# Three large GpSimd instructions in place of twelve small ones, in a later place of each step, with ScalarE's order changed to match

## The chip, the core and the metric

The kernel runs on one core of a Trainium2 chip. Its engines are TensorE (matrix products, results in PSUM), VectorE, ScalarE and GpSimd (elementwise work; in the profile DVE, ACT and POOL), and SyncE (SP), whose queue issues all DMA transfers. Each engine works through its own instructions in order, and they wait for each other by semaphores. The metric is the time of one execution on the device, in microseconds. The median of three runs before is 868.62 us (866.61 to 869.22).

## The reference

Sixteen graphs with 512 nodes and 256 features go through two blocks. The first normalizes, applies ReLU, runs two hypergraph convolutions over the incidence `H = (adj != 0)` with a LayerNorm between them, and adds its inputs. The second is an attention-like diffusion over `adj * exp(leaky_relu(...))` with three terms.

```python
h = jnp.maximum(_layernorm(x, axis=-1), 0.0)
x = x + _L0_gnn_ref(h, adj, ...)     # hypergraph_conv, relu, layer_norm, hypergraph_conv, + h
h = jnp.maximum(_layernorm(x, axis=-1), 0.0)
x = x + _L1_gnn_ref(h, adj, ...)
# _L1: Xw = X @ Wv + bv; e = leaky_relu(sj + si + ab); A_exp = A * exp(e); rows divided by their sums
#      H = sum_k Xk @ Wk[k] + bk[k], with Xk+1 = transition @ Xk; relu(H)
```

## The kernel before

The work is a software pipeline over the batch of 16 graphs. `run_steps` runs every engine through the steps k = -1, 0, 1, then a hardware loop over pairs of steps (2 to 13), then 14 to 17. In step k an engine does the middle part of graph k (`s.here`), the attention part of graph k-1 (`s.prev`), the last product of graph k-2 (`s.prev2`), and the first part of graph k+1 (`s.next`). A graph has four tiles of 128 nodes (`TI = 4`). `wait(engine, semaphore, at(s, ahead, tile))` waits until a tile of graph k+ahead is done.

All float32 values that TensorE multiplies exactly are split in two parts: `x_hi`, a rounded copy in the fp32r format, and `x_lo`, the rest. So each product comes as two or three matmuls, and for each there is a copy (mostly on ScalarE) and a subtraction (on VectorE or GpSimd).

TensorE's order in a step is: `u` (incidence by `part_a`), the first two `v` tiles, `z`, transposes of `xl`, the other `v` tiles, `y2` (products with `wk_hi`, `wk_lo`), `y10` tile 0, transposes of `si`, `y10` tile 1, transposes of `r_sb`, `y10` tiles 2 and 3, then `y` (`part_a` and `part_b` by `w2_hi`, `w2_lo`; here called the products `y`), `p`, `g`, the products of `h_hi` and `h_lo` for the next graph, and `o`. The results alternate between the PSUM tensors `ps0` and `ps1`, with four banks each. Tile t of `y` goes to bank t+1 of `ps1`, the one where tile t of `y10` was, so it waits for ScalarE's copy of that (`y10_out`, L576, semaphore `ac_y10`). It also waits for VectorE's `part_b` (`lo_of_nt`, L1097).

VectorE's order around there is fixed: `mult_a(0)` (`e_sb` times `adjt_sb`, L1104), `lo_of_nt(0)`, `mult_a(1)`, `lo_of_nt(1)`, `lo_of_a(0)` (`a_lo`, L1110), `mult_a(2)`, `lo_of_nt(2)`, `lo_of_a(1)`, `mult_a(3)`, `lo_of_nt(3)`, `lo_of_a(2)`, `lo_of_a(3)`, and then `sums(1)` (`hw`, L891), which releases a half of the next adjacency load.

GpSimd's part: `rs_of_x` and `rs_r` (a power of -1/2 for the norms), `skip = xin + b2_row` (L384), `h_parts` (per tile: `skip += h_f` L364, `h_hi` L367, `h_lo` L370), the output additions `x1 += y10` (L397, L408), `y10 += bk_row` (L415, which first waits for VectorE's last `a_lo`, semaphore `dv_alo`), `part_b` of `g` (L419) and `p_lo` (L424). In step 1 there is also `wk_lo` (L389), once, which TensorE needs for the first `y2`.

ScalarE's part: `x_of` makes `xl`, `h_of` makes `h_f` of the next graph, `relu`, `xt_of`, `relu_v`, `y2_of`, then a long stretch of `y10_out`, `spread`, `exp`, `nt_hi` (L581), `hi_of_a` (`a_hi`, L586) and `eps_of_rows` (`er`, L566).

## Time and profile before

| | us |
|---|---|
| median of three runs | 868.62 (866.61 to 869.22) |
| the profiled execution | 866.61 |
| its span | 864.5 |
| TensorE busy (matmuls) | 837.8, 97% |
| VectorE busy | 634.6, 73% |
| ScalarE busy | 474.9, 55% |
| GpSimd busy | 420.4, 49% |

The busy shares of the page are averages over the span. The timeline lists the instructions of an engine in order of time: its start, its duration, its line and tiles, and in brackets the idle time before it with what ended it. Neighbours of one kind are merged in one row with their count, and their durations then run from the first start to the last end. An instruction's duration contains some 0.1 us in which the next one has already started.

### The profile page before, as it was taken

The numbers are of one execution on the slowest core, as the hardware profiler recorded it, in microseconds if no ns is written. First come the engines' busy times: TensorE is split into PE (matmuls) and PEld (weight loads), VectorE is DVE, ScalarE is ACT, GpSimd is POOL, SyncE is SP. The second block draws the span as 40 slices with busy tenths as digits, with TensorE's granted clock in tenths as the row PEclk, the third lists the DMA queues.
The fourth block names the chain that finished last, engine by engine and source line by source line (L and its number), as shares of the span: only waits on it lengthen the run. The fifth ranks groups of instructions, "written<-read, shape, count | busy, mean of one in ns | idle before, by whom it ended". The sixth has DMA issues, their size and how long they took to land.

```text
span 864.5 us, 16769 instructions
## 1 busy us (share of the span) xinstructions
PE 837.8 (97%) x5876; PEld 773.2 (89%) x5876; DVE 634.6 (73%) x1726; ACT 474.9 (55%) x1001; POOL 420.4 (49%) x587
## 2 busy tenths in 40 slices
PE   7996999999999999999999999999999999999998
PEld 7784998989899898999989898998989999898887
DVE  6776586877858687785868778586877858686645
ACT  3344648366564836656483665648366564835643
POOL 5567154472735447173544727354471735442211
PEclk9998999999999999999999999999999999999999
DMA  8140111304021130402113040211304021020000
GB/s 284 46 135 25 39 73 50 110 14 147 0 92 65 49 109 10 148 0 87 71 49 109 13 145 0 94 64 49 109 10 148 0 89 69 26 74 19 7 25 25
DMA packets 39807, 57.83 MB, mean 67 GB/s; under 512 B 2528, under 2 KB 20960, under 8 KB 39776
## 3 DMA queue, kind: packets, MB, share of 16 engines
q1 hardware_dynamic: 39776, 57.42, 19.7%
q8 instruction: 18, 0.29, 0.1%
q14 instruction: 13, 0.11, 0.0%
HBM read 49.03 MB, written 8.39 MB: 66 GB/s over the span
## 4 chain that ended last, share of the span: by engine, by line
PE 66%; ACT 14%; DVE 11%; issue 4%; POOL 4%; DMA 1%; SPq 0%; DVEq 0%; ACTq 0%; POOLq 0%
PE ps L647 64%; ACT e_sb L553 5%; DVE part_b L1097 3%; POOL part_b L419 3%; ACT e_sb L559 2%; ACT part_a L581 2%; DVE e_sb L1104 2%; DVE a_lo L1110 2%; ACT p_hi L630 2%; PE ps L744 2%; DVE st_x L883 1%; ACT y L576 1%; ACT a_hi L586 1%; ACT part_b L634 1%; DVE hw L891 1%
## 5 line engine op out<-in xcount | busy, mean ns | idle before, releaser
L647 PE MATMUL ps<-w_hi,part_b 128*128 128x256 f32 (+1 forms) x512 | 155.3, 338 | 2.6 <-DVE part_b L910 2.6
L415 POOL TENSOR_TENSOR y<-y,bk_row 128x256 f32<-128x256 f32 x64 | 50.0, 811 | 190.2 <-DVE a_lo L1110 190.2
L647 PEld LDWEIGHTS ps<-w_hi,part_b 128*128 128x128 f32 x512 | 96.2, 188 | 14.7 <-DVE part_b L910 3.6
L419 POOL TENSOR_TENSOR part_b<-xl,part_b 128x256 fp32r<-128x256 f32 x60 | 57.2, 982 | 106.2 <-ACT part_b L634 106.2
L647 PE MATMUL ps<-wk_hi,xt_hi 128*128 128x258 f32 (+1 forms) x256 | 90.0, 352 | 7.9 <-POOL wk_lo L389 6.8
L630 ACT ACTIVATE p_hi<-y 128x256 fp32r<-128x256 f32 x64 | 25.6, 418 | 115.1 <-DVE y L1161 115.1
L647 PE MATMUL ps<-wk_hi,xt_lo 128*128 128x258 f32 (+1 forms) x256 | 87.3, 341 | 0.0
L647 PE MATMUL ps<-wk_lo,xt_hi 128*128 128x258 f32 (+1 forms) x256 | 87.2, 341 | 0.0
L647 PE MATMUL ps<-w_hi,part_a 128*128 128x256 f32 x256 | 76.4, 299 | 4.4 <-DVE part_b L1097 2.4
L1104 DVE TENSOR_TENSOR e_sb<-e_sb,adjt_sb 128x512 f32<-128x512 f32 x64 | 43.9, 685 | 43.7 <-ACT e_sb L559 43.7
L647 PE MATMUL ps<-w_lo,part_a 128*128 128x256 f32 x256 | 72.0, 281 | 0.0
L1097 DVE TENSOR_TENSOR part_b<-ps,part_a 128x512 fp32r<-128x512 f32 x64 | 43.7, 686 | 35.6 <-ACT part_a L581 35.6
L460 ACT ACTIVATE part_b<-ps 128x512 fp32r<-128x512 f32 x32 | 19.2, 599 | 91.0 <-PE ps L647 91.0
L647 PE MATMUL ps<-part_b,inct 128*128 128x256 f32 x512 | 66.4, 283 | 2.4 <-DVE part_b L1207 1.1
L647 PEld LDWEIGHTS ps<-part_b,inct 128*128 128x128 f32 x512 | 62.1, 188 | 5.4 <-POOL part_b L419 3.9
L647 PE MATMUL ps<-p_hi,a_hi 128*128 128x256 f32 x256 | 64.7, 286 | 0.6 <-DVE x L1243 0.6
L647 PE MATMUL ps<-inct,part_a 128*128 128x512 f32 x256 | 62.9, 397 | 1.9 <-DVE part_a L1222 1.9
L647 PE MATMUL ps<-y_lo,a_hi 128*128 128x256 f32 x256 | 63.8, 281 | 0.0
L647 PE MATMUL ps<-y_hi,a_hi 128*128 128x258 f32 x256 | 63.7, 282 | 0.0
L647 PE MATMUL ps<-p_lo,a_hi 128*128 128x256 f32 x256 | 63.3, 281 | 0.0
L647 PE MATMUL ps<-h_hi,inc 128*128 128x258 f32 x256 | 61.8, 282 | 1.6 <-DVE h_lo L1143 1.6
L647 PE MATMUL ps<-part_a,inc 128*128 128x256 f32 x512 | 62.6, 279 | 0.4 <-DVE part_a L1132 0.4
(138 smaller groups left out, 2524.9 us busy)
## 6 DMA issues: line engine op xcount, KB each, us to landing
adjt_sb<-in_adj_t SPq DMA_DIRECT2D x16, 1024.0 KB, 5.7
adj_sb<-in_adj SPq DMA_DIRECT2D x31, 512.0 KB, 3.4
xin<-in_x SPq DMA_DIRECT2D x15, 512.0 KB, 4.3
out_dram<-x SPq DMA_DIRECT2D x15, 512.0 KB, 3.2
w_row<-in_adj SPq DMA_DIRECT2D x16, 256.0 KB, 3.6
e_sb<-in_w_t SPq DMA_DIRECT2D x2, 512.0 KB, 9.8
y<-in_wk SPq DMA_DIRECT2D x3, 256.0 KB, 9.0
xin<-in_x SPq DMA_DIRECT2D x4, 128.0 KB, 2.1
```

The source lines that it names most:

```text
L415: pool.tensor_tensor(y10[:, t, D:], y10[:, t, D:], bk_row[:, :], ALU.add).then_inc(po_y0, 1)
L419: pool.tensor_tensor(part_b[:, t, D:], g_f[:, t, :], f32(part_b[:, t, 0:D]), ALU.subtract).then_inc(po_glo, 1)
L460: act.activation(part_b[:, d, :], ps0[:, d, :], ACT.Copy).then_inc(ac_u, 2)
L553: act.activation(e_sb[:, t, :], ps1[:, 0, :], ACT.Abs, bias=sj[:, bank:bank + 1]).then_inc(ac_abs, 1)
L559: act.activation(e_sb[:, t, :], e_sb[:, t, :], ACT.Exp, bias=sj_mid[:, bank:bank + 1], scale=ARM).then_inc(ac_exp, 1)
L581: act.activation(part_a[:, t, :], ps0[:, t, :], ACT.Copy).then_inc(ac_nt, 1)
L630: act.activation(p_hi[:, t, :], y10[:, t, 0:D], ACT.Copy).then_inc(ac_p, 1)
L647: return pe.matmul(dst, stationary, moving, start=first, stop=last, skip_group_check=True)
L744: last = pe.transpose(ps0[:, t, col(2 * j + d)], xl[:, 2 * t + j, col(d)], ident[:, :])
L1097: dve.tensor_tensor(part_b[:, t, :], ps0[:, t, :], f32(part_a[:, t, :]), ALU.subtract).then_inc(dv_ntlo, 1)
L1104: dve.tensor_tensor(e_sb[:, t, :], e_sb[:, t, :], adjt_sb[:, o, t, :], ALU.mult).then_inc(dv_a, 1)
L1110: dve.tensor_tensor(a_lo[:, t, :], e_sb[:, t, :], f32(a_hi[:, t, :]), ALU.subtract).then_inc(dv_alo, 1)
```

## The change

`h_parts` is removed from GpSimd. Its work is done by three instructions over all four tiles: `h_hi`, `h_lo` and then `skip`, in that order. They stand behind the last `x1` addition of the step, and wait for all four tiles of `h_f`. In step 1 this is also behind `wk_lo`. The `y10` additions lose their wait for `dv_alo`. On ScalarE the four `h_of` move from between the `relu` of graph k to behind `relu_v` and between the `y2_of`; `relu(0)` moves ahead of two `x_of`; and in the long stretch `hi_of_a(1)`, `nt_hi(2)`, `nt_hi(3)`, `hi_of_a(2)` and `er` now come ahead of `y10_out(2)` and `y10_out(3)`. The instructions of TensorE and VectorE are the same, in the same order.

```diff
--- before.py
+++ after.py
@@ -354,22 +354,6 @@
                 pool.tensor_tensor(rs_x[:, lo_t:hi_t], v_x[:, lo_t:hi_t], minus_half[:, lo_t:hi_t],
                                    ALU.pow).then_inc(po_rsx, 4)
 
-            def h_parts(s):
-                o = 1 - s.par
-                if s.next:
-                    wait(pool, pe_m, at(s, 0))
-                    for t in range(TI):
-                        wait(pool, ac_hf, at(s, 1, t))
-                        wait(pool, po_xb, at(s, 1, t))
-                        pool.tensor_tensor(skip[:, o, t, :], skip[:, o, t, :], h_f[:, t, :],
-                                           ALU.add).then_inc(po_skip, 1)
-                        if s.k != -1:
-                            pool.tensor_scalar(h_hi[:, t, 0:D], h_f[:, t, :], 1.0, 0.0, ALU.mult,
-                                               ALU.add).then_inc(h_hi_made, 1)
-                            wait(pool, h_hi_made, at(s, 1, t))
-                            pool.tensor_tensor(h_lo[:, t, :], h_f[:, t, :], f32(h_hi[:, t, 0:D]),
-                                               ALU.subtract).then_inc(h_lo_made, 1)
-
             def step(s):
                 q, o = s.par, 1 - s.par
                 if s.k != 0 and (s.next or s.prev):
@@ -382,8 +366,6 @@
                         if s.k == -1:
                             pool.wait_ge(ld_x0[c], 16)
                         pool.tensor_tensor(skip[:, o, c, :], xin[:, c, :], b2_row[:, :], ALU.add).then_inc(po_xb, 1)
-                if s.k != 0:
-                    h_parts(s)
                 if s.k == 1:
                     pool.wait_ge(su_wkhi, 1)
                     pool.tensor_tensor(wk_lo[:, :, :], wk_f, f32(wk_hi[:, :, :]), ALU.subtract).then_inc(su_wklo, 1)
@@ -402,14 +384,25 @@
                     pool.tensor_tensor(rs_r[:, :], v_r[:, :], minus_half[:, 0:TI], ALU.pow).then_inc(po_rsr, 4)
                 if s.k == 0:
                     rs_of_x(s)
+                if s.next:
+                    wait(pool, pe_m, at(s, 0))
+                    wait(pool, ac_hf, at(s, 1))
                 if s.prev2 and s.prev:
                     for t in range(TI - 1, TI):
                         wait(pool, ac_v, at(s, -2, t))
                         pool.tensor_tensor(x1[:, q, t, :], y10[:, t, D:], x1[:, q, t, :], ALU.add).then_inc(po_out, 1)
-                if s.k == 0:
-                    h_parts(s)
+                if s.next and s.k != -1:
+
+                    pool.tensor_scalar(h_hi[:, :, 0:D], h_f[:, :, :], 1.0, 0.0, ALU.mult,
+                                       ALU.add).then_inc(h_hi_made, 4)
+                    wait(pool, h_hi_made, at(s, 1))
+                    pool.tensor_tensor(h_lo[:, :, :], h_f[:, :, :], f32(h_hi[:, :, 0:D]),
+                                       ALU.subtract).then_inc(h_lo_made, 4)
+                if s.next:
+
+                    wait(pool, po_xb, at(s, 1))
+                    pool.tensor_tensor(skip[:, o], skip[:, o], h_f[:, :, :], ALU.add).then_inc(po_skip, 4)
                 if s.prev:
-                    wait(pool, dv_alo, at(s, -1))
                     for t in range(TI):
                         wait(pool, ac_y10, at(s, -1, t))
                         pool.tensor_tensor(y10[:, t, D:], y10[:, t, D:], bk_row[:, :], ALU.add).then_inc(po_y0, 1)
@@ -484,7 +477,6 @@
                         if t == 0:
                             wait(act, dv_nbx, at(s, 1))
                             wait(act, po_skip, at(s, 0))
-                            wait(act, h_lo_made, at(s, 0))
                         if s.k == -1:
                             act.activation(h_hi[:, t, 0:D], xin[:, t, :], ACT.Relu, bias=nb_x[:, t:t + 1],
                                            scale=rs_x[:, t:t + 1]).then_inc(h_hi_made, 1)
@@ -503,16 +495,10 @@
 
                 x_of(0)
                 x_of(1)
+                relu(0)
                 x_of(2)
                 x_of(3)
-                if s.k != 0:
-                    h_of(0)
-                relu(0)
-                if s.k != 0:
-                    h_of(1)
                 relu(1)
-                if s.k != 0:
-                    h_of(2)
                 relu(2)
                 xt_of(0)
                 relu(3)
@@ -528,16 +514,21 @@
                                    ACT.Copy).then_inc(su_wk, 1)
                     act.wait_ge(su_c, 1)
                     act.activation(c_e[:, :], ps1[:, 2, 1:2], ACT.Identity, bias=c_e[:, :]).then_inc(su_c, 1)
-                if s.k != 0:
-                    h_of(3)
                 relu_v(0)
                 relu_v(1)
+                if s.k != 0:
+                    h_of(0)
+                    h_of(1)
                 y2_of(0)
+                if s.k != 0:
+                    h_of(2)
                 y2_of(1)
                 relu_v(2)
                 y2_of(2)
                 relu_v(3)
                 y2_of(3)
+                if s.k != 0:
+                    h_of(3)
                 if s.k == -1:
                     act.wait_ge(ld_w1, 16)
                     act.activation(w1_hi[:, :, :], w1_f, ACT.Copy).then_inc(su_w1hi, 1)
@@ -598,18 +589,17 @@
                 hi_of_a(0)
                 nt_hi(1)
                 exp(3)
+                hi_of_a(1)
                 nt_hi(2)
-                hi_of_a(1)
-                if s.here:
-                    y10_out(2)
                 nt_hi(3)
                 hi_of_a(2)
-                if s.here:
-                    y10_out(3)
                 eps_of_rows()
                 if s.k == 0:
                     for t in range(TI):
                         h_of(t)
+                if s.here:
+                    y10_out(2)
+                    y10_out(3)
                 hi_of_a(3)
                 if not s.here:
                     y10_out(2)
```

GpSimd in step 1, where `wk_lo` is made (before, then after; `b2_row` is the bias added to the inputs):

```order
L354 TENSOR_TENSOR rs_x<-v_x,minus_half 128x8
L384 TENSOR_TENSOR skip<-xin,b2_row 128x256 x4
L364 TENSOR_TENSOR skip<-skip,h_f 128x256
L367 TENSOR_SCALAR h_hi<-h_f 128x256
L370 TENSOR_TENSOR h_lo<-h_f,h_hi 128x256
...
L389 TENSOR_TENSOR wk_lo<-y10,wk_hi 128x1540
L400 TENSOR_SCALAR v_r<-mv_r 128x4
```

```order
L354 TENSOR_TENSOR rs_x<-v_x,minus_half 128x8
L368 TENSOR_TENSOR skip<-xin,b2_row 128x256 x4
L371 TENSOR_TENSOR wk_lo<-y10,wk_hi 128x1540
L382 TENSOR_SCALAR v_r<-mv_r 128x4
L384 TENSOR_TENSOR rs_r<-v_r,minus_half 128x4
L396 TENSOR_SCALAR h_hi<-h_f 128x4x256
L399 TENSOR_TENSOR h_lo<-h_f,h_hi 128x1024
L404 TENSOR_TENSOR skip<-skip,h_f 128x1024
```

`wk_lo` stood behind four rounds of three small instructions, and now stands ahead of the three large ones.

GpSimd in a step of the loop, from the last small `h_lo` or the first `x1` addition on (before, then after; the rows of L72 compute values of semaphores):

```order
L370 TENSOR_TENSOR h_lo<-h_f,h_hi 128x256
L72 REGISTER_ALU
L397 TENSOR_TENSOR x1<-y10,x1 128x256
...
L400 TENSOR_SCALAR v_r<-mv_r 128x4
L402 TENSOR_TENSOR rs_r<-v_r,minus_half 128x4
L72 REGISTER_ALU
L408 TENSOR_TENSOR x1<-y10,x1 128x256
L72 REGISTER_ALU
L415 TENSOR_TENSOR y10<-y10,bk_row 128x256
```

```order
L379 TENSOR_TENSOR x1<-y10,x1 128x256
L72 REGISTER_ALU
L382 TENSOR_SCALAR v_r<-mv_r 128x4
L384 TENSOR_TENSOR rs_r<-v_r,minus_half 128x4
L72 REGISTER_ALU
L393 TENSOR_TENSOR x1<-y10,x1 128x256
L396 TENSOR_SCALAR h_hi<-h_f 128x4x256
L399 TENSOR_TENSOR h_lo<-h_f,h_hi 128x1024
L404 TENSOR_TENSOR skip<-skip,h_f 128x1024
L72 REGISTER_ALU
L408 TENSOR_TENSOR y10<-y10,bk_row 128x256
```

Three large instructions stand between the last `x1` addition and the first `y10` addition, where there was only a wait.

ScalarE in a step of the loop, in the stretch in which `part_a` (for the products `y`) and `a_hi` are made (before, then after):

```order
L559 ACTIVATE e_sb<-e_sb,sj_mid 128x512
L581 ACTIVATE part_a<-ps0 128x512
L586 ACTIVATE a_hi<-e_sb 128x512
L576 ACTIVATE y10<-ps1 128x512
L581 ACTIVATE part_a<-ps0 128x512
L586 ACTIVATE a_hi<-e_sb 128x512
L576 ACTIVATE y10<-ps1 128x512
L566 ACTIVATE er<-si,ln_eps 128x2 x2
L586 ACTIVATE a_hi<-e_sb 128x512
```

```order
L550 ACTIVATE e_sb<-e_sb,sj_mid 128x512
L577 ACTIVATE a_hi<-e_sb 128x512
L572 ACTIVATE part_a<-ps0 128x512 x2
L577 ACTIVATE a_hi<-e_sb 128x512
L557 ACTIVATE er<-si,ln_eps 128x2 x2
L567 ACTIVATE y10<-ps1 128x512 x2
L577 ACTIVATE a_hi<-e_sb 128x512
```

The copies `y10(2)` and `y10(3)` stood one behind each of two `a_hi`, and now stand together behind the third `a_hi` and `er`.

## Rows read from the trace of the kernel before

**Rows 1.** The page, busy us with share of the span and instructions.

```profile
PE 837.8 (97%) x5876; PEld 773.2 (89%) x5876; DVE 634.6 (73%) x1726; ACT 474.9 (55%) x1001; POOL 420.4 (49%) x587
```

**Rows 2.** Timeline of TensorE in step 1: start, us, instruction, idle before.

```profile
85.52 0.58 PE L647 MATMUL ps<-wk_hi,xt_hi 128*128 128x258 f32 x1 [6.83 <-POOL wk_lo L389]
...
91.37 0.60 PE L788 MATMUL ps<-ident,si 128*128 128x128 f32 x4
```

**Rows 3.** Timeline of GpSimd in step 1.

```profile
70.56 3.29 POOL L384 TENSOR_TENSOR skip<-xin,b_row 128x256 f32<-128x256 f32 x4
...
82.29 3.17 POOL L389 TENSOR_TENSOR wk_lo<-y,wk_hi 128x1540 fp32r<-128x1540 f32 x1
```

**Rows 4.** Busy by window: length, PE, PEld, DVE, ACT, POOL, granted clock, DMA share, GB/s.

```profile
75.00:90.00 15.00, 8.18 (x46) 7.35 (x45) 7.17 (x17) 5.84 (x12) 10.59 (x14) 0.77 0.12 36
```

**Rows 5.** Timeline of TensorE in a steady step: `y2`, `si`, the products `y`, `p`.

```profile
439.76 0.28 PE L647 MATMUL ps<-wk_hi,xt_hi 128*128 128x258 f32 x1
...
444.03 0.60 PE L788 MATMUL ps<-ident,si 128*128 128x128 f32 x4
...
450.40 0.28 PE L647 MATMUL ps<-w_hi,part_a 128*128 128x256 f32 x1
...
451.83 0.37 PE L647 MATMUL ps<-w_hi,part_a 128*128 128x256 f32 x1
...
453.69 0.38 PE L647 MATMUL ps<-w_hi,part_a 128*128 128x256 f32 x1 [0.18 <-DVE part_b L1097]
...
456.95 0.28 PE L647 MATMUL ps<-y_hi,a_hi 128*128 128x258 f32 x1
```

**Rows 6.** Timeline of VectorE in the same step.

```profile
446.71 0.69 DVE L1104 TENSOR_TENSOR e_sb<-e_sb,adjt_sb 128x512 f32<-128x512 f32 x1 [2.71 <-ACT e_sb L559]
...
450.06 0.68 DVE L1104 TENSOR_TENSOR e_sb<-e_sb,adjt_sb 128x512 f32<-128x512 f32 x1
451.07 0.69 DVE L1097 TENSOR_TENSOR part_b<-ps,part_a 128x512 fp32r<-128x512 f32 x1 [0.32 <-ACT part_a L581]
...
456.48 0.68 DVE L891 SCALAR_TENSOR_TENSOR hw<-adj_sb,w_row 128x512 f32<-128x512 f32 x1
```

**Rows 7.** Timeline of ScalarE in the same step.

```profile
444.31 0.60 ACT L576 ACTIVATE y<-ps 128x512 f32<-128x512 f32 x1 [1.09 <-PE ps L647]
...
451.96 0.68 ACT L586 ACTIVATE a_hi<-e_sb 128x512 fp32r<-128x512 f32 x1
452.49 0.65 ACT L576 ACTIVATE y<-ps 128x512 f32<-128x512 f32 x1
...
454.44 0.56 ACT L566 ACTIVATE er<-si,ln_eps 128x2 f32<-128x2 f32 x2
```

**Rows 8.** Timeline of GpSimd in the same step.

```profile
442.97 0.19 POOL L400 TENSOR_SCALAR v_r<-mv_r 128x4 f32<-128x4 f32 x1
...
444.31 0.73 POOL L408 TENSOR_TENSOR x<-y,x 128x256 f32<-128x256 f32 x1
456.72 1.04 POOL L415 TENSOR_TENSOR y<-y,bk_row 128x256 f32<-128x256 f32 x1 [11.68 <-DVE a_lo L1110]
```

**Rows 9.** Timeline of VectorE in step 1.

```profile
79.12 0.68 DVE L930 TENSOR_TENSOR xt_lo<-ps,xt_hi 128x512 fp32r<-128x512 f32 x1
```

**Rows 10.** Instructions of tile `h_f`: min/median/max ns, first and last start.

```profile
L367 POOL TENSOR_SCALAR h_hi<-h_f x60: 398/406/418, 48.4 to 742.0; 128x256 fp32r<-128x256 f32 x60
...
L1143 DVE TENSOR_TENSOR h_lo<-h_f,h_hi x4: 412/940/946, 13.0 to 15.6; 128x256 fp32r<-128x256 f32 x4
```

**Rows 11.** Timeline of GpSimd at the kernel's start.

```profile
16.57 2.39 POOL L430 TENSOR_TENSOR w_lo<-e_sb,w_hi 128x1024 fp32r<-128x1024 f32 x1 [1.18 <-ACT w_hi L543]
```

**Rows 12.** Timeline of VectorE at the kernel's start.

```profile
16.64 2.86 DVE L891 SCALAR_TENSOR_TENSOR hw<-adj_sb,w_row 128x512 f32<-128x512 f32 x1
```

**Rows 13.** Timeline of VectorE in the steady step, behind the dense stretch.

```profile
457.09 1.65 DVE L1132 SCALAR_TENSOR_TENSOR part_a<-ps,rs_r,part_a 128x256 fp32r<-128x256 f32 x4
460.66 0.76 DVE L904 TENSOR_SCALAR inc<-adj_sb 128x512 fp32r<-128x512 f32 x2 [1.92 <-DMA adj_sb<-in_adj]
```

## The prediction

> **What bounds the kernel now.** I read the page first: TensorE is busy for 97% of the span [rows 1], so a change is worth what it does to TensorE's own gaps; VectorE, ScalarE and GpSimd count only where TensorE waits for them. Then the timeline of TensorE, step by step, for those gaps. Two places matter.
>
> The first is a single one. In step 1 TensorE stands idle for 6.83 us before the first product with `wk_hi`, and the releaser is GpSimd's `wk_lo` [rows 2]. That is one 3.17 us instruction which GpSimd reaches only at 82.29, because its twelve `h_parts` instructions stand ahead of it; GpSimd had finished the additions before those at 73.85 [rows 3]. The stall has an aftermath: the window around it has a granted clock of 0.77 [rows 4], and the way from the first product behind it to the transposes of `si` takes 91.37 - 85.52 = 5.85 us, where the same 30 matmuls of a later step take 444.03 - 439.76 = 4.27 us [rows 2, 5].
>
> The second repeats. A steady step is 50.4 us, with TensorE almost closed. Its one soft spot is the products `y` (12 matmuls for each of four tiles, from 450.40 to 456.95 [rows 5]). A tile of them takes 451.83 - 450.40 = 1.43 us, four would take 5.72, they take 6.55: 0.83 us is waiting, for VectorE's `part_b` (`lo_of_nt`). There VectorE is dense: nine instructions from 451.07 to 456.48, one every 0.60 us, with no idle time [rows 6], and ScalarE has none either [rows 7]. GpSimd is idle in that stretch, from the end of its last `x1` addition at 445.04 until 456.72, where `dv_alo` lets it go on [rows 8]. So the change must be judged by what it puts on GpSimd and ScalarE between 445 and 457.
>
> **What goes: the stall of step 1.** `h_parts` now stands behind `wk_lo`. `wk_hi` exists long before, so `wk_lo` runs at 73.85 to 77.0. What is late next is VectorE's `xt_lo`, done at 79.12 + 0.68 = 79.80 [rows 9]; the products start at about 79.87 instead of 85.52: 5.65 us. The remaining idle time is 1.2 us instead of 6.83, after which I expect full clock, so the slow stretch goes too: 5.85 - 4.27 = 1.58. **Gain: 7.2 us, once.**
>
> **What moves on ScalarE, first half.** The four `h_f` go behind `relu_v` and between the `y2_hi` copies, and two `x_of` behind `relu(0)`. Each takes under 0.6 us and lands in a gap in which ScalarE waits for TensorE; the last one falls into the 1.09 us ahead of the `y10` copy at 444.31 [rows 7] and ends at about 443.7. TensorE reads `h_lo` only behind the products `p`, which start at 456.95, and the products `g`. Nothing on the path: 0. If it failed to fit, each `y2` copy would be late by up to 0.5 us. The load of `xin` waits for `h_f`, but on SyncE's queue it stands behind the output store, which waits for the last `x1` addition until 445.04: 0.
>
> **What moves on GpSimd.** Twelve instructions of 0.4 to 0.75 us that ran between 431 and 441 become three: `h_hi`, `h_lo` and `skip` over all four tiles, and they start behind the last `x1` addition, at 444.31 + 0.70 = 445.01. No row shows `h_hi` in this size. Four times the 406 ns of the small one [rows 10] is the upper bound, 1.62. The small one and a tiny one of 4 elements (0.19 [rows 8]) give 0.85 ns per element and 0.19 fixed, so 1.06; I take that, since it is the only slope there is. For the two-input ones the row `w_lo`, 128x1024, says 2.39 [rows 11]; four small ones at 0.70, the distance of two such starts, would be 2.8, the upper bound. So `h_hi` 445.01 to 446.07 and `h_lo` 446.15 to 448.54.
>
> **What that does to VectorE.** VectorE's `hw` issued at 16.64 beside the 2.39 us `w_lo` took 2.86 us where the same instruction takes 0.68 at 456.48: it ended 0.5 us behind GpSimd's, so it did not run until that one was over [rows 6, 11, 12]. `h_lo` on VectorE shows 940 ns at the median beside GpSimd's additions and 412 alone [rows 10]. But the four `y_lo` at 457.09, of which one input is PSUM, keep their 0.41 us each beside GpSimd's additions [rows 13]. So a VectorE instruction with both inputs in SBUF waits for the whole GpSimd instruction, and one with a PSUM input does not. Of VectorE's dense stretch, `e_sb` (L1104) and `a_lo` (L1110) are of the first sort, `part_b` (L1097) of the second. The two engines take turns: the one that has waited goes next.
>
> The Trainium skill (SBUF — State Buffer, section "SBUF: two separate sides") calls the port pair that VectorE and GpSimd share an exclusive lock for the whole instruction, and names two SBUF inputs as a case of it. By that rule the time comes out as below; were it not to hold for the new instructions, the first rival's 862 to 867 would come.
>
> The schedule of one steady step, on these terms:
> - `e_sb(0)`, ready at 446.71, waits for `h_lo` until 448.45 and ends at 449.1. `part_b(0)` follows only one slot ahead of `e_sb(1)`, at 449.45, for ScalarE's sake: no loss yet. `skip` waited for `e_sb(0)` and holds from 449.0 for 2.2 us, to 451.2.
> - `e_sb(1)`, due at 450.06, gets through at 451.2 and leaves VectorE free at 451.8, where it was 450.66. `part_b(1)` starts at 451.75 instead of 451.07: tile 1 of `y` starts at 452.5, 0.67 late.
> - The waiting `dv_alo` that held GpSimd's `y10` additions is gone. The first two follow at once, each holding for 0.54 us; one of them delays `e_sb(2)`: `a_lo(0)` 452.35, `e_sb(2)` 453.45 to 454.05, `part_b(2)` to 454.7.
> - ScalarE: in the old order the copy `y10(2)` stood ahead of `a_hi(2)`, at 452.49 [rows 7]. It now stands behind `a_hi(2)`, which needs `e_sb(2)`, and behind the two `er` (0.37): `a_hi(2)` 454.15, `er` one slot of 0.52 later at 454.67, `y10(2)` 455.05 to 455.70. Tile 2 of `y` overwrites that bank of PSUM and waits for the copy: it starts at 455.77 instead of 453.69, 2.08 late.
> - Tile 3 has its inputs by then: 457.20, and the products `p` start at 458.63 instead of 456.95. **TensorE is 1.68 us late.**
> - VectorE's last `a_lo` ends at about 458.2 instead of 456.48 (one more addition between). The adjacency load is issued behind the `hw` after it and its landing decides VectorE's next work (1.92 us idle at 460.66 [rows 13]); it shifts by the same 1.7. So nothing downstream gives the delay back.
>
> Steps 2 to 14 have all of this: 13 x 1.7 = 22.1 us. Step 1 has no `x1` addition ahead, so the big instructions run 1.25 us earlier, `skip` is out at 450.0 and mainly the late `y10(2)` remains: 0.7. Step 15 makes no `h` parts but has the new ScalarE order: 0.5. In the last steps nothing else moves. At the start, the additions of step -1 become one 2.39 us instruction, beside VectorE work of the same kind; it may cost or give up to 2 us, and I take 0.
>
> **Sum.** The profiled execution took 866.61 us (span 864.5), which is the lowest of the three; the median is 2.0 above. 866.6 - 7.2 + 22.1 + 0.7 + 0.5 = 882.7; I add 1 for the profiled run being the low one: **883.7 us**. With the bounds: the same walk with 1.3 per step instead of 1.7 (`skip` out 0.3 earlier) gives 877.5. With `h_hi` 1.62 and the others 2.8, `h_lo` starts only behind `e_sb(0)`, `skip` holds until 452.5, `y10(2)` comes at 457.1, and a step loses 3.1: 13 x 3.1 = 40, 901 us.
>
> **Rivals.**
> - *The big GpSimd instructions hold nobody up.* Then VectorE is where it was and only ScalarE's order counts: `y10(2)` at 453.86 to 454.5, tile 2 0.8 late and `p` 0.5 late, of which later waits take some. 14 x 0.2 to 0.5, less 7.2: 862 to 867. Against it: [rows 10 to 12]. For it: those are instructions at the kernel's start. 11%.
> - *The lock holds, but less is lost*, since the waits fall so that `e_sb(1)` slips in ahead of `skip`, or a later wait gives back half: 0.5 to 0.9 per step, 868 to 876. 10%.
> - *The upper durations hold*, and each step loses about 3 us: 893 to 902. For it: the 3-dimensional pattern of `h_hi`. 15%.
> - *The forecast*, 1.3 to 2.5 per step: 876 to 893. 64%.
> The stall of step 1 goes in all of them. That it does not (another input late) would add 5 us to each; in no row is there a candidate.
>
> **How the numbers follow.** The range takes in the forecast, most of the second rival and a part of the third: 872 to 896. Under 0.3% (2.6 us) a difference can't be told from none. Faster by more: 0.09 (most of the first rival). Within: 0.06. Slower by more: 0.85, of which the condition is that a 2.4 us GpSimd instruction is under way when `e_sb(0)` or `e_sb(1)` is due.
>
> **What would show it.** In the profile after: no wait for `wk_lo` above 0.1 us, and a granted clock of 1.00 around 80 us. `e_sb` rows of 1.5 to 2.6 us where [rows 6] have 0.68 and 0.69. TensorE waits in front of the `y` products, released by ScalarE's `y10` copy and VectorE's `part_b`, 1 to 2 us in each step, and steps of 52.1 us. If the `e_sb` rows still read 0.68, the first rival is right; if steps are over 53 us, the third.

## The result and the profile after

The changed kernel takes 888.9 us (median of four runs, 888.4 to 889.81) against 868.89 for the kernel before on the same chip: 1.0238 times, 95% interval 1.0218 to 1.0257. It is slower by 20.0 us; 883.7 was forecast, 14.8 more than the median before. The profiled execution took 890.62 us, its span is 888.8.

The page of the changed kernel, busy us with share and instructions ([rows 1]):

```profile
PE 838.6 (94%) x5876; PEld 774.4 (87%) x5876; DVE 687.6 (77%) x1726; ACT 476.6 (54%) x1001; POOL 420.2 (47%) x449
```

TensorE's work is the same; its share fell because it waits more. VectorE executes the same 1726 instructions, but shows 53 us more of "busy": `e_sb` 89.4 us instead of 43.9 and `a_lo` 50.6 instead of 42.4. That is waiting inside instructions, as the rows below show. The view of waits of the changed kernel says for whom TensorE stands (us in total, times, longest):

```profile
PE ps L637 <- ACT y L567: 23.4, 15, 1.7
PE ps L637 <- DVE part_b L1087: 9.1, 14, 1.1
PE ps L637 <- DVE part_a L1212: 4.0, 1, 4.0
...
PE ps L637 <- DVE xt_lo L920: 1.3, 1, 1.3
```

The 6.83 us for `wk_lo` [rows 2] is gone, and two waits of each step have come: 15 for ScalarE's `y10` copy (L567) and 14 for VectorE's `part_b` (L1087). 32.5 us of waiting stand there; before, the same view has 2.4 us for `part_b` (L1097) and none for the copy.

The same steady step as in [rows 5 to 8] begins at 433.8 in this trace (423.9 before), so 9.9 us are to be taken off when a start is compared. VectorE's dense stretch ([rows 6]):

```profile
456.66 2.42 DVE L1094 TENSOR_TENSOR e_sb<-e_sb,adjt_sb 128x512 f32<-128x512 f32 x1 [2.71 <-ACT e_sb L550]
459.41 0.69 DVE L1087 TENSOR_TENSOR part_b<-ps,part_a 128x512 fp32r<-128x512 f32 x1 [0.34 <-ACT part_a L572]
460.02 1.88 DVE L1094 TENSOR_TENSOR e_sb<-e_sb,adjt_sb 128x512 f32<-128x512 f32 x1
461.83 0.68 DVE L1087 TENSOR_TENSOR part_b<-ps,part_a 128x512 fp32r<-128x512 f32 x1
462.43 0.68 DVE L1100 TENSOR_TENSOR a_lo<-e_sb,a_hi 128x512 fp32r<-128x512 f32 x1
463.03 1.23 DVE L1094 TENSOR_TENSOR e_sb<-e_sb,adjt_sb 128x512 f32<-128x512 f32 x1
...
466.58 1.82 DVE L1100 TENSOR_TENSOR a_lo<-e_sb,a_hi 128x512 fp32r<-128x512 f32 x2
468.32 0.68 DVE L881 SCALAR_TENSOR_TENSOR hw<-adj_sb,w_row 128x512 f32<-128x512 f32 x1
```

GpSimd in the same stretch ([rows 8]):

```profile
455.13 1.05 POOL L396 TENSOR_SCALAR h_hi<-h_f 128x1024 fp32r<-128x1024 f32 x1
456.33 2.20 POOL L399 TENSOR_TENSOR h_lo<-h_f,h_hi 128x1024 fp32r<-128x1024 f32 x1
458.49 2.87 POOL L404 TENSOR_TENSOR skip<-skip,h_f 128x1024 f32<-128x1024 f32 x1
461.32 2.38 POOL L408 TENSOR_TENSOR y<-y,bk_row 128x256 f32<-128x256 f32 x2
465.85 2.00 POOL L408 TENSOR_TENSOR y<-y,bk_row 128x256 f32<-128x256 f32 x2 [2.15 <-ACT y L567]
```

Read the two side by side. `e_sb(0)` begins at 456.66 under `h_lo` (456.33 to 458.53) and ends at 459.08, 0.55 behind it. `e_sb(1)` begins at 460.02 under `skip` (to 461.36) and ends at 461.90. `e_sb(2)` and the last `a_lo` each meet a `y10` addition and take 1.23 instead of 0.68. Each `part_b`, with its PSUM input, keeps its 0.68. `skip` in its turn waited for `e_sb(0)`: its 2.87 are 2.40 in experiment 9, where no VectorE instruction holds it. The Trainium skill (SBUF — State Buffer, section "SBUF: two separate sides") has the shared port pair as a lock that whoever starts first holds for the whole instruction; the trace agrees in all four places where VectorE waits.

TensorE's products `y` of that step ([rows 5]):

```profile
460.35 0.28 PE L637 MATMUL ps<-w_hi,part_a 128*128 128x256 f32 x1
...
462.56 0.39 PE L637 MATMUL ps<-w_hi,part_a 128*128 128x256 f32 x1 [0.62 <-DVE part_b L1087]
...
465.82 0.39 PE L637 MATMUL ps<-w_hi,part_a 128*128 128x256 f32 x1 [1.57 <-ACT y L567]
...
468.80 0.28 PE L637 MATMUL ps<-y_hi,a_hi 128*128 128x258 f32 x1
```

`p` starts 35.0 us after the step's first product, against 33.05 before (456.95 - 423.9): 1.95 late. The ScalarE side of it ([rows 7]):

```profile
464.29 0.63 ACT L577 ACTIVATE a_hi<-e_sb 128x512 fp32r<-128x512 f32 x1 [0.74 <-DVE e_sb L1094]
464.83 0.47 ACT L557 ACTIVATE er<-si,ln_eps 128x2 f32<-128x2 f32 x2
465.20 1.06 ACT L567 ACTIVATE y<-ps 128x512 f32<-128x512 f32 x2
```

The sizes that no row of before showed, from the view of tile `h_f` of the changed kernel (min/median/max ns; [rows 10]):

```profile
L404 POOL TENSOR_TENSOR skip<-skip,h_f x16: 2383/2865/2872, 14.2 to 772.7; 128x1024 f32<-128x1024 f32 x16
L396 POOL TENSOR_SCALAR h_hi<-h_f x15: 1047/1048/1291, 51.5 to 769.3; 128x1024 fp32r<-128x1024 f32 x15
L399 POOL TENSOR_TENSOR h_lo<-h_f,h_hi x15: 2192/2196/2198, 53.0 to 770.5; 128x1024 fp32r<-128x1024 f32 x15
```

The kernel's start and step 1 of the changed kernel, TensorE, then VectorE (start alone), then GpSimd ([rows 2, 3, 11, 12]):

```profile
22.70 6.25 PE L637 MATMUL ps<-inct,part_a 128*128 128x512 f32 x16 [3.97 <-DVE part_a L1212]
...
75.62 1.05 PE L637 MATMUL ps<-w_hi,part_b 128*128 128x512 f32 x2
...
79.23 0.63 PE L637 MATMUL ps<-w_hi,part_b 128*128 128x512 f32 x2
...
83.85 0.36 PE L637 MATMUL ps<-wk_hi,xt_hi 128*128 128x258 f32 x1 [1.25 <-DVE xt_lo L920]
```

```profile
14.46 2.88 DVE L881 SCALAR_TENSOR_TENSOR hw<-adj_sb,w_row 128x512 f32<-128x512 f32 x1
...
17.39 2.73 DVE L881 SCALAR_TENSOR_TENSOR hw<-adj_sb,w_row 128x512 f32<-128x512 f32 x1
```

```profile
14.21 2.58 POOL L404 TENSOR_TENSOR skip<-skip,h_f 128x1024 f32<-128x1024 f32 x1 [1.81 <-ACT h_f L483]
16.76 2.82 POOL L423 TENSOR_TENSOR w_lo<-e_sb,w_hi 128x1024 fp32r<-128x1024 f32 x1
...
76.13 3.21 POOL L371 TENSOR_TENSOR wk_lo<-y,wk_hi 128x1540 fp32r<-128x1540 f32 x1
```

And windows of it (length, PE, PEld, DVE, ACT, POOL, granted clock, DMA share, GB/s; [rows 4]):

```profile
75.00:90.00 15.00, 13.75 (x71) 11.56 (x70) 10.14 (x26) 9.38 (x19) 7.26 (x6) 0.89 0.05 14
20.00:28.00 8.00, 5.29 (x13) 4.22 (x14) 5.94 (x20) 2.38 (x5) 3.86 (x9) 0.57 0.41 111
74.00:79.00 5.00, 4.70 (x14) 3.64 (x15) 3.09 (x9) 2.39 (x5) 5.00 (x4) 0.66 0.00 0
```

The stall of step 1 is gone and the clock behind 79 us is full, but the lower level of TensorE's clock (1.2 of its 2.4 GHz) now stands at two other places: in the `u` products of step 0, behind the idle 3.97 us, and in the `z` products of step 1, where a pair takes 1.05 us instead of 0.63.

Where the 24.3 us between the two spans (864.5 and 888.8) lie, from the starts of the steps (their first `u` product) in both traces:

| stretch | before | after | difference | forecast |
|---|---|---|---|---|
| up to step 0 | 22.1 | 22.7 | +0.6 | 0 |
| step 0 | 44.2 | 45.9 | +1.6 | 0 |
| step 1 | 54.9 | 50.5 | -4.4 | -6.5 |
| steps 2 to 14 | 655.2 | 681.0 | +25.8 | +22.1 |
| from step 15 on | 88.1 | 88.8 | +0.7 | +0.5 |

The first two rows need care. Experiments 2, 3 and 11 below have the start of the kernel before, and step 1 begins in their traces at 67.8, 67.8 and 66.4 us, in that of the kernel before at 66.3. The changed kernel again and experiments 4 to 7 have the start of the change, and step 1 begins at 67.3, 67.5, 68.9, 68.2 and 68.1, in that of the changed kernel above at 68.6. So one pair of traces can be off by more than a microsecond there, and of the +2.2 about 1 is what the means of the two groups (67.1 and 68.1) show.

### The profile page after: what moved, and what is told of

It reads as the page before. It is cut to its first block, busy times and chain, and to the rows that moved or that the text cites. A ratio compares the mean times of both kernels' runs of the same rounds, so it can differ in the third digit from the quotient of the medians.

```text
span 888.8 us, 16585 instructions
## 1 busy us (share of the span) xinstructions
PE 838.6 (94%) x5876; PEld 774.4 (87%) x5876; DVE 687.6 (77%) x1726; ACT 476.6 (54%) x1001; POOL 420.2 (47%) x449
## 4 chain that ended last, share of the span: by engine, by line
PE 59%; ACT 13%; DVE 11%; issue 8%; POOL 5%; SPq 2%; DMA 2%; ACTq 0%; DVEq 0%; POOLq 0%
PE ps L637 57%; ACT e_sb L544 5%; DVE e_sb L1094 4%; POOL part_b L412 3%; DVE part_b L1087 2%; ACT y L567 2%; PE ps L734 1%; ACT e_sb L550 1%; ACT p_hi L620 1%; DVE a_lo L1100 1%; SPq L302 1%; ACT part_b L624 1%; DVE st_x L873 1%; ACT part_a L572 1%; DVE hw L881 1%
## 5 line engine op out<-in xcount | busy, mean ns | idle before, releaser
L1094 DVE TENSOR_TENSOR e_sb<-e_sb,adjt_sb 128x512 f32<-128x512 f32 x64 | 89.4, 1396 | 43.7 <-ACT e_sb L550 43.7
L637 PEld LDWEIGHTS ps<-w_hi,part_b 128*128 128x128 f32 x512 | 97.0, 189 | 15.1 <-DVE part_b L900 3.6
L379 POOL TENSOR_TENSOR x<-y,x 128x256 f32<-128x256 f32 x45 | 32.6, 738 | 142.3 <-ACT y L489 142.3
L408 POOL TENSOR_TENSOR y<-y,bk_row 128x256 f32<-128x256 f32 x64 | 67.5, 1074 | 47.4 <-ACT y L567 47.4
L637 PEld LDWEIGHTS ps<-w_hi,part_a 128*128 128x128 f32 x256 | 48.2, 188 | 39.9 <-issue 17.9
L467 ACT ACTIVATE r_sb<-r_sb 128x512 f32<-128x512 f32 x64 | 40.1, 626 | 61.0 <-DVE r_sb L1016 61.0
L637 PE MATMUL ps<-inct,part_a 128*128 128x512 f32 x256 | 64.7, 406 | 4.0 <-DVE part_a L1212 4.0
```

The costliest lines, as they stand in the source:

```text
L379: pool.tensor_tensor(x1[:, q, t, :], y10[:, t, D:], x1[:, q, t, :], ALU.add).then_inc(po_out, 1)
L408: pool.tensor_tensor(y10[:, t, D:], y10[:, t, D:], bk_row[:, :], ALU.add).then_inc(po_y0, 1)
L467: act.activation(r_sb[:, t, :], r_sb[:, t, :], ACT.Relu).then_inc(ac_relu, 1)
L637: return pe.matmul(dst, stationary, moving, start=first, stop=last, skip_group_check=True)
L1094: dve.tensor_tensor(e_sb[:, t, :], e_sb[:, t, :], adjt_sb[:, o, t, :], ALU.mult).then_inc(dv_a, 1)
```

## The experiments

They ran on three chips: 2 to 5 on one, 7, 8, 10 and 11 on another, 1, 6, 9 and 12 on a third. The kernel before takes 865.9 us (median) on each of the three, where it took 868.9 on that of the result; times are given as ratios to it, with the 95% interval. The times that the texts of experiments 2 to 5 expect were reckoned from the 868.9 and 888.9 of the result, so their differences to these are what can be compared. "Step" is the mean distance of the starts of steps 2 to 15 in the profiled execution. Kernels with the same steady step differ little in it between two of these chips: 49.50 in both experiments 11 and 12, 52.17 in experiment 1 and 52.08 in experiment 10.

**1. The changed kernel again, as the scale**

> The changed kernel once more, on the chip of the experiments, so that their steps can be set against it row by row. Expected: 1.022 to 1.026 times the kernel before, 885 to 888.5 us, the steps 52.0 to 52.3 us; e_sb of chunk 0 to 2 again 2.4, 1.9 and 1.2 us. Should its steps be under 51.8 us, the differences of the experiments to the changed kernel have to be taken smaller by as much.

Measured: 1.0241 (1.0213 to 1.0268), 886.81 us, step 52.17. The four VectorE durations come again (2.43, 1.89, 1.22, last `a_lo` 1.23). The kernel of experiment 2, whose steady steps are those of the kernel before, has 50.17. So a step loses 2.0 us here too, and the rest of the section divides up these 2.0.

**2. The gain alone: `wk_lo` first, nothing else changed**

```diff
+                if s.k == 1:
+                    pool.wait_ge(su_wkhi, 1)
+                    pool.tensor_tensor(wk_lo[:, :, :], wk_f, f32(wk_hi[:, :, :]), ALU.subtract).then_inc(su_wklo, 1)
                 if s.k != 0:
                     h_parts(s)
-                if s.k == 1:
-                    pool.wait_ge(su_wkhi, 1)
-                    pool.tensor_tensor(wk_lo[:, :, :], wk_f, f32(wk_hi[:, :, :]), ALU.subtract).then_inc(su_wklo, 1)
```

> The kernel before, with one thing of the change: in step 1 GpSimd makes wk_lo ahead of its small h parts. Theory (the stall of step 1 is worth 5.6 us of waiting and 1.6 us of half-speed matmuls behind it, and nothing in the loop moves): 862 us, the wait for wk_lo is gone, steps of the loop stay at 50.4 us. Rival (a shorter stall elsewhere in the first steps brings half-speed stretches too, so that part is given back, as the changed kernel's first steps suggest): 864 to 866 us.

Measured: 0.9923 (0.9906 to 0.9939), 859.52 us: 6.3 us less, where 6.9 (862 from 868.9) was expected; the rival of 3 to 5 us is out. Step 1 takes 49.5 us instead of 54.9, and the steady step keeps the starts of its instructions (`e_sb(0)` at 22.86, `p` at 33.10 us of the step, as before). The useful part of the change is these three lines, and it needs none of the rest.

**3. ScalarE's new order of the long stretch alone, in the kernel before**

```diff
-                nt_hi(2)
                 hi_of_a(1)
-                if s.here:
-                    y10_out(2)
+                nt_hi(2)
                 nt_hi(3)
                 hi_of_a(2)
-                if s.here:
-                    y10_out(3)
                 eps_of_rows()
                 if s.k == 0:
                     for t in range(TI):
                         h_of(t)
+                if s.here:
+                    y10_out(2)
+                    y10_out(3)
```

> The kernel before, with only ScalarE's new order in the long stretch (y10(2) and y10(3) behind a_hi(2) and er). Theory: VectorE stays as it was, tile 2 of the products y waits for the copy and starts 0.8 us late, and 0.2 to 0.5 us of it reach the next step: 872 to 876 us. Rival (the order costs only because VectorE is held up, alone it is hidden): 869 us, within 1 us of before.

Measured: 1.0101 (1.0079 to 1.0123), 875.28 us; step 50.71, 0.5 above experiment 2. TensorE waits 15 times for the `y10` copy, 1.1 us at the longest. That is 9.4 us more than before, where at most 7 were expected. The rest of the loss is not in the steady steps: step 1 took 58.2 us, with a granted clock of 0.73 and 0.55 in it; that ScalarE's order did this is not shown. Waits in front of `y` then cost 0.5 of the 2.0 even without a large GpSimd instruction.

```profile
75.00:90.00 15.00, 8.18 (x35) 6.72 (x34) 7.32 (x16) 5.39 (x10) 11.89 (x16) 0.73 0.11 36
90.00:95.00 5.00, 5.00 (x24) 4.82 (x23) 1.69 (x6) 1.53 (x4) 0.00 (x0) 0.55 0.00 0
```

**4. The changed kernel with ScalarE's old order**: `y10_out(2)` again behind `hi_of_a(1)`, `y10_out(3)` again behind `hi_of_a(2)`.

```diff
-                hi_of_a(1)
                 nt_hi(2)
+                hi_of_a(1)
+                if s.here:
+                    y10_out(2)
                 nt_hi(3)
                 hi_of_a(2)
+                if s.here:
+                    y10_out(3)
                 eps_of_rows()
...
-                if s.here:
-                    y10_out(2)
-                    y10_out(3)
```

> The changed kernel with ScalarE's old order in the long stretch. Theory: TensorE's waits for the y10 copy (23.4 us in all) mostly go, but VectorE's hw, and with it the next adjacency load, stays 1.9 us late in every step, so the time moves by only 0 to 4 us: 885 to 889 us. Rival (TensorE's path through the y10 copy is the one that sets the step): 14 times 0.6 us less, 880 us.

Measured: 1.0136 (1.0118 to 1.0155), 878.03 us; step 51.58: 0.59 less, 8.8 us in all, as the rival had it. The first theory, with 0 to 4 us, under which VectorE's late `hw` and the load behind it keep the step long, fell. With the copy out of the way TensorE waits 30 times, all for `part_b`:

```profile
PE ps L638 <- DVE part_b L1088: 19.4, 30, 1.1
```

**5. The changed kernel with the wait for the last `a_lo` put back**

```diff
                 if s.prev:
+                    wait(pool, dv_alo, at(s, -1))
                     for t in range(TI):
                         wait(pool, ac_y10, at(s, -1, t))
```

> The changed kernel with the wait for dv_alo back ahead of GpSimd's y10 additions. Theory (each addition that is under way holds a VectorE instruction with two SBUF inputs for 0.55 us, two of them on the path): steps 1.1 us shorter, 873 to 875 us; e_sb(2) and the last a_lo read 0.68 us again, e_sb(0) and e_sb(1) stay at 2.4 and 1.9 us. Rival (only the large instructions matter): 887 to 889 us.

Measured: 1.0127 (1.011 to 1.0144), 877.22 us; step 51.49, 0.68 less. `e_sb(2)` and the last `a_lo` are back at 0.68, `e_sb(0)` and `e_sb(1)` keep 2.43 and 1.89. The direction and the rows are as the theory said, its 1.1 us per step was too much. The wait that the change dropped was worth 9.6 us: it kept GpSimd's additions out of VectorE's dense stretch.

**6. Both parts taken back together**

```diff
+                    wait(pool, dv_alo, at(s, -1))
...
-                hi_of_a(1)
                 nt_hi(2)
+                hi_of_a(1)
+                if s.here:
+                    y10_out(2)
...
```

(The second part goes on as in experiment 4.)

> The changed kernel with two parts taken back together: ScalarE's old order (as in e3_change_old_scalar_order) and the wait for the last a_lo ahead of the y10 additions (as in e4_change_with_alo_wait). What is left is GpSimd's large h_lo and skip beside the e_sb of chunks 0 and 1. Theory (three causes in a row on the way to p: late e_sb(1), the y10 copies, the y10 additions beside e_sb(2) and the last a_lo; each of the two single edits took about 0.6 us from the step): together they take 0.7 to 1.2 us, step 50.9 to 51.4 us, time 1.004 to 1.012 times the kernel before. Rival (both edits free the same wait): step 51.4 to 51.6 us as with either alone, 1.012 to 1.014.

Measured: 1.0059 (1.0039 to 1.0079), 871.22 us; step 50.97, 1.20 less than the changed kernel; 0.59 and 0.68 add up to 1.27. So the two are nearly independent parts of the 2.0, and the remaining 0.80 is put down to the large `h_lo` and `skip` beside `e_sb(0)` and `e_sb(1)`. VectorE in the steady step of this kernel shows just these two:

```profile
446.57 2.43 DVE L1096 TENSOR_TENSOR e_sb<-e_sb,adjt_sb 128x512 f32<-128x512 f32 x1 [2.71 <-ACT e_sb L551]
...
449.93 1.90 DVE L1096 TENSOR_TENSOR e_sb<-e_sb,adjt_sb 128x512 f32<-128x512 f32 x1
...
452.96 0.68 DVE L1096 TENSOR_TENSOR e_sb<-e_sb,adjt_sb 128x512 f32<-128x512 f32 x1
```

**7. The large `skip` shortened to one tile**

This kernel leaves out the `skip` addition of three of four tiles from step 1 on, so its result is wrong; it is there for its times alone.

```diff
-                    pool.tensor_tensor(skip[:, o], skip[:, o], h_f[:, :, :], ALU.add).then_inc(po_skip, 4)
+                    if s.k not in (-1, 0):
+                        pool.tensor_tensor(skip[:, o, 0, :], skip[:, o, 0, :], h_f[:, 0, :],
+                                           ALU.add).then_inc(po_skip, 4)
+                    else:
+                        pool.tensor_tensor(skip[:, o], skip[:, o], h_f[:, :, :], ALU.add).then_inc(po_skip, 4)
```

> The changed kernel, in which from step 1 on the skip addition is done on tile 0 alone (128x512 instead of 128x2048); the other three tiles' skip additions are left out, so h enters the sum for those tiles differently. Theory (VectorE's additions of two SBUF inputs stand until GpSimd's whole operation is over): h_lo still holds e_sb of chunk 0 for 2.4 us, but e_sb of chunk 1 and 2 and the last a_lo (1.88, 1.23 and 1.22 us in the changed kernel) fall back to 0.7 to 0.9 us; the product y of tile 2 and p start 0.9 to 1.4 us earlier in the step, step 51.0 to 51.5 us, time 1.003 to 1.014 times the kernel before. Rival (e_sb is slow because of its own place or its PSUM operand, and ScalarE's order alone sets the +1.98 us): those four keep over 1.2 us each and the step stays above 52.0 us.

(The width named there is that of one tile in this kernel's rows 128x256, of all four 128x1024.) Measured: 1.0026 (1.0014 to 1.0037), 868.08 us; step 50.76: 1.41 less, more than the 0.9 to 1.4 of the theory. `e_sb(1)` takes 0.92 instead of 1.88, with `h_lo` and so `e_sb(0)` unchanged:

```profile
445.92 2.43 DVE L1098 TENSOR_TENSOR e_sb<-e_sb,adjt_sb 128x512 f32<-128x512 f32 x1 [2.71 <-ACT e_sb L554]
...
449.27 0.92 DVE L1098 TENSOR_TENSOR e_sb<-e_sb,adjt_sb 128x512 f32<-128x512 f32 x1
...
451.49 0.68 DVE L1098 TENSOR_TENSOR e_sb<-e_sb,adjt_sb 128x512 f32<-128x512 f32 x1
```

The extra gain is explained by the last row: the first two `y10` additions now run at 25.8 and 26.5 us of the step, ahead of `e_sb(2)`, which keeps its 0.68. One thing of the theory missed: the last `a_lo` still takes 1.22, beside the last `y10` addition. And a late `e_sb(0)` costs TensorE nothing that can be seen: `p` starts at 33.69 here and at 33.67 in experiment 3, which has the same order on ScalarE and an `e_sb(0)` of 0.69. `e_sb(1)` is the one that counts. An `e_sb` with its place and its operands unchanged becomes fast as soon as GpSimd's instruction is short: what held it was GpSimd's instruction, and no property of `e_sb`.

**8. Small instructions at the new place** (`h_hi` and `skip` likewise)

```diff
-                    pool.tensor_tensor(h_lo[:, :, :], h_f[:, :, :], f32(h_hi[:, :, 0:D]),
-                                       ALU.subtract).then_inc(h_lo_made, 4)
+                    for t in range(TI):
+                        wait(pool, h_hi_made, at(s, 1, t))
+                        pool.tensor_tensor(h_lo[:, t, :], h_f[:, t, :], f32(h_hi[:, t, 0:D]),
+                                           ALU.subtract).then_inc(h_lo_made, 1)
```

> The changed kernel with GpSimd's three operations on all four tiles cut back into twelve of one tile each (four h_hi, four h_lo, four skip additions), left at the new place, behind the last x addition. Same result. Theory (what costs is the place: GpSimd now works on two SBUF inputs while VectorE makes e_sb and the last a_lo): the twelve take the same GpSimd time as the three, VectorE's additions meet the h_lo and skip ones one by one (each waits up to 0.7 us instead of up to 2.4), so the first e_sb is less late, but a later one is more so; the product y of tile 2 and with it p start about as late as in the changed kernel: step 52.0 to 52.6 us against 52.4, time 1.02 to 1.03 times the kernel before. Rival (what costs is the length of the large operations, 2.20 and 2.87 us): e_sb never waits more than 0.7 us, e_sb of chunk 1 is done before 27.0 us of the step instead of 28.0, the step falls to 50.6 to 51.4 us and the time to 1.000 to 1.012 times the kernel before.

Measured: 1.028 (1.0258 to 1.0301), 889.78 us; step 52.67, just over the 52.0 to 52.6 of the theory. The place costs, whatever the length: `e_sb(0)` falls to 1.24 and `e_sb(1)` to 0.94, but `a_lo(0)`, `e_sb(2)` and `e_sb(3)` rise to 1.2 each, because GpSimd is at work until 34 us of the step. The steps come in two lengths, 52.3 and 53.2, six of the 13 long. The idle time of 2.0 to 2.1 us in front of `y` tile 2 stands in all of them; in a long one it is followed by matmuls at the lower clock. VectorE's `e_sb(0)`, TensorE's wait, and the windows of this kernel:

```profile
454.42 1.24 DVE L1096 TENSOR_TENSOR e_sb<-e_sb,adjt_sb 128x512 f32<-128x512 f32 x1 [2.71 <-ACT e_sb L552]
```

```profile
463.28 0.39 PE L639 MATMUL ps<-w_hi,part_a 128*128 128x256 f32 x1 [2.05 <-ACT y L569]
```

```profile
463.20:464.40 1.20, 1.12 (x9) 1.12 (x10) 1.20 (x2) 0.84 (x3) 1.20 (x2) 0.95 0.00 0
464.40:467.60 3.20, 3.20 (x17) 3.20 (x17) 3.20 (x7) 1.51 (x4) 1.44 (x2) 0.50 0.00 0
```

**9. Large instructions at the old place, in the kernel before**

```diff
-                    for t in range(TI):
-                        wait(pool, ac_hf, at(s, 1, t))
-                        wait(pool, po_xb, at(s, 1, t))
-                        pool.tensor_tensor(skip[:, o, t, :], skip[:, o, t, :], h_f[:, t, :],
-                                           ALU.add).then_inc(po_skip, 1)
...
+                    wait(pool, ac_hf, at(s, 1))
...
+                    wait(pool, po_xb, at(s, 1))
+                    pool.tensor_tensor(skip[:, o], skip[:, o], h_f[:, :, :], ALU.add).then_inc(po_skip, 4)
```

> The kernel before with its twelve h operations of one tile put together as three on all tiles, but left ahead of the x additions. Same result. They can start only when the last tile of h is there (about 15.0 us of the step) and take 1.05 + 2.2 + 2.1 us, so the x additions and v_r end near 21 to 24 us instead of 19 to 20. Theory (a large operation is bad at any place where a dependent step is near; here it is not VectorE but ScalarE's first y10 copy, at 20.45 us, that waits): the copy comes 1 to 3 us later, e_sb and the softmax of chunk 0 after it, step 50.8 to 53 us, time 1.01 to 1.05 times the kernel before. Rival (ScalarE's and TensorE's slack covers it): 0.998 to 1.005.

Measured: 1.0245 (1.0218 to 1.0271), 887.0 us; step 51.39, 1.22 above experiment 2. The first `y10` copy comes at 21.63 us of the step instead of 20.45 and everything behind it is 1.2 late. Step 1 takes 58.8 us, since `wk_lo` is now later still:

```profile
PE ps L645 <- POOL wk_lo L387: 10.8, 1, 10.8
```

The `e_sb` and `a_lo` keep 0.68 here, since GpSimd's large instructions run from 15.1 to 20.9 us of the step. So size alone is bad as well, by another way: the large ones wait for the last tile of `h_f`, the `x1` additions behind them are late, and ScalarE's `y10` copy waits for those, 13 times with 29.6 us in all.

**10. The start: `skip` by tile in the stage ahead of step 0**

```diff
-                if s.next:
+                if s.next and s.k != -1:
                     wait(pool, pe_m, at(s, 0))
...
-                if s.next:
+                if s.k == -1:
+                    for t in range(TI):
+                        wait(pool, ac_hf, at(s, 1, t))
+                        wait(pool, po_xb, at(s, 1, t))
+                        pool.tensor_tensor(skip[:, o, t, :], skip[:, o, t, :], h_f[:, t, :],
+                                           ALU.add).then_inc(po_skip, 1)
+                elif s.next:
```

> The changed kernel, but in the stage ahead of the first step the skip addition is again four additions of one tile, each as soon as its tile of h and of x is there; steps 0 to 15 as changed. Same result. Theory (the one addition of 2.58 us on all tiles holds VectorE's hw at 14.46 us for 2.88 us, TensorE then stands 3.97 us for part_a and does the first u products at half clock): hw is done in under 1.2 us, TensorE stands under 2 us there, step 0 starts at 20.5 to 21.5 us instead of 22.7 and no half clock lies at 21 to 28 us unless it moves elsewhere: time 1 to 3 us under the changed kernel (1.0200 to 1.0227 times the kernel before instead of 1.0238). Rival (half clock comes anyway, only at another place): step 0 starts earlier by 1 us or more but the span is within 0.7 us of the changed kernel's.

Measured: 1.0228 (1.0209 to 1.0247), 884.55 us, 2.3 below experiment 1, with intervals that overlap. Half of the theory held: the granted clock is 1.00 from 22 to 28 us, where experiment 1 has 0.72, and also in step 1. But step 0 starts at 22.4 (22.3 there), since the second `hw` still meets `w_lo`. And nothing is gained by the start: step 1 begins at 67.25 here and at 67.27 there, with and without the lower clock in step 0. Of the 2.8 us between the two spans 1.6 lie in step 1, 48.8 us here and 50.4 there, where the `z` products ran at the lower clock. VectorE's two `hw`:

```profile
16.34 0.68 DVE L887 SCALAR_TENSOR_TENSOR hw<-adj_sb,w_row 128x512 f32<-128x512 f32 x1
...
17.06 2.76 DVE L887 SCALAR_TENSOR_TENSOR hw<-adj_sb,w_row 128x512 f32<-128x512 f32 x1
```

**11. A better kernel: experiment 2 with another order on VectorE**

```diff
-                mult_a(2)
                 lo_of_nt(2)
+                mult_a(2)
                 lo_of_a(1)
-                mult_a(3)
                 lo_of_nt(3)
-                lo_of_a(2)
-                lo_of_a(3)
+                mult_a(3)
                 if s.k != -1:
                     sums(1)
+                lo_of_a(2)
+                lo_of_a(3)
```

> The kernel before with wk_lo ahead of h_hi and h_lo in step 1 (as in e1_wk_lo_first), and in VectorE's order of each step the low half of a tile's normed rows ahead of the next tile's product, and the sums for chunk 1 ahead of the low halves of a of tiles 2 and 3. Same result. Theory (TensorE in the first half of a step waits for VectorE's part_b and ScalarE's y copies by turns, so an earlier e_sb of chunk 1 brings forward the product y of tile 2 and p): step 49.8 to 50.2 us against 50.3, time 0.982 to 0.993 times the kernel before. Rival (the two orders only swap which copy is last): as e1_wk_lo_first, 0.990 to 0.996, or slower than it where the low halves of a come too late for the gate's products.

Measured: 0.9806 (0.9788 to 0.9823), 848.18 us; step 49.50, both just under the ranges of the theory. The four `y` tiles are 1.44, 1.52 and 1.50 us apart, `p` starts at 32.49, and the adjacency load is issued 1.2 us earlier.

**12. The same with the start mended**

```diff
                     wait(pool, pe_m, at(s, 0))
+                    if s.k == -1:
+                        wait(pool, ac_hf, at(s, 1))
                     for t in range(TI):
```

> The kernel of e10_wk_first_vector_order in which, in the stage ahead of the first step alone, GpSimd's four skip additions wait until the last tile of h is there. Same result. Theory (in that stage three of VectorE's four h_lo take 0.94 us, since a skip addition runs beside each, and the first products of h wait for them; then GpSimd's w_lo of 2.4 us holds the second hw for 2.8 us): h_lo fall to 0.41 us, the h products start 1.3 to 1.6 us earlier, both hw take 1.1 to 1.3 us, step 0 starts at 19.5 to 20.5 us instead of 22.1: 845.5 to 847 us, 0.977 to 0.979 times the kernel before. Rival (the granted clock or the loads of step 0 give it back): within 0.7 us of e10.

Measured: 0.977 (0.9744 to 0.9795), 846.09 us, the lowest median of this study and within the range of the theory. VectorE at the start of it:

```profile
12.55 1.59 DVE L1145 TENSOR_TENSOR h_lo<-h_f,h_hi 128x256 fp32r<-128x256 f32 x4
14.06 1.22 DVE L893 SCALAR_TENSOR_TENSOR hw<-adj_sb,w_row 128x512 f32<-128x512 f32 x1
...
15.32 1.11 DVE L893 SCALAR_TENSOR_TENSOR hw<-adj_sb,w_row 128x512 f32<-128x512 f32 x1
```

Step 0 starts at 19.5 us instead of 22.1, but the profiled span is only 0.9 shorter than in experiment 11: step 1 takes 48.9 us instead of 47.3, with a granted clock of 0.73 from 70 to 76 us where experiment 11 has 1.00. The intervals of 11 and 12 overlap, so the order of the two rests on the medians, 2.1 us apart.

## Why the prediction was right or wrong

**The direction and the mechanism held.** The steady step lengthens by the way that was walked through, and each link can be read at its place: the large instructions are under way when `e_sb(0)` and `e_sb(1)` are due, and a late `e_sb(1)`, the early `y10` additions and the moved `y10(2)` copy follow each other to a late `p`. Experiments 4 to 7 take these apart. (The four rows at 457.09 that the prediction calls `y_lo` are those of `part_a`, L1132, in [rows 13]; their PSUM input and their time are as it says.)

| in the steady step | forecast | measured |
|---|---|---|
| `h_hi` | 1.06 | 1.05 |
| `h_lo` | 2.39 | 2.20 |
| end of `e_sb(0)` | 25.2 | 25.3 |
| end of `e_sb(1)` | 27.9 | 28.1 |
| `y` tile 1 starts | 28.6 | 28.8 |
| `y` tile 2 starts | 31.87 | 32.02 |
| `p` starts, late by | 1.68 | 1.95 |
| step longer by | 1.7 | 1.98 |

(Times from the step's first product.)

**The largest term was mis-sized by 3.7 us:** "13 x 1.7 = 22.1" measured 25.8. `skip` takes 2.4 and not 2.2 and ends 0.25 later than assumed, `e_sb(1)` with it; and the second `y10` addition, itself held by VectorE, delays `e_sb(2)` by 0.55 and lets it end at 30.45, not 30.15. Both lie ahead of `y10(2)`, and tile 2 starts 0.15 later than forecast. From there to `p` it is 2.98 us instead of 2.86, another 0.12.

**The gain of step 1 was over-estimated.** The step "5.65 us" for the stall held in the waits: `wk_lo` is gone from them and `xt_lo` is next, with 1.25 us. What failed is the sentence "after which I expect full clock, so the slow stretch goes too". Full clock did stand at that place, but the lower level moved to the `z` products ahead of it, where 7.26 us stand between first `z` product and the transposes (74.30 to 81.56) against 5.70 in the kernel before. Step 1 gave 4.4 instead of 6.5. Experiment 10, with full clock in step 1, took 48.8 us for it, 6.1 below the 54.9 of before: so the lower clock is 1.6 of the 2.1 that were missing. Experiment 2, without the large instructions, gave 6.3 in all, where 7.2 was forecast for this part.

**The start was not 0.** The term "it may cost or give up to 2 us, and I take 0" measured +2.2 up to step 1 in the pair of traces, just over its bound, of which about 1 is common to all traces of either start (above). The rows show how it works: the large `skip` waits for the last tile of `h_f`, so VectorE's four `h_lo` are no longer held (1.59 us instead of 3.01), but `hw` is, for 2.88. The next `hw` is under `w_lo` in both kernels (2.73 and 2.86). TensorE idles for 3.97 us, and the `u` products behind that run at the lower clock. That this clock is the cost is not shown: experiment 10 has full clock there and reaches step 1 no earlier than experiment 1. What step 0 loses otherwise stays open.

**ScalarE's first half cost nothing**, as forecast: until `e_sb(0)` at 22.85 the steady step of before and after is the same to 0.02 us, the `y10` copy at 20.45 in both.

**The rivals.** That the large instructions hold nobody up fell with the `e_sb` rows. That less is lost fell with the step of 52.4. The upper durations fell with 1.05 and 2.20. The forecast's own range of 876 to 893 held the result. The sum was 16.1 us and the spans differ by 24.3: 8.2 were missing, 3.7 in steps 2 to 14, 2.1 in step 1, 2.2 in the start and 0.2 behind step 14, all to the same side. In the times of the profiled executions it is 7.9. That the median came out only 5.2 above the forecast is due to the 1 us added for the low run and to a profiled execution after that lies 1.7 above its own median.
